# First attention on TensorE: the next sequence's projections moved from before the turns of the probabilities to the end of the slot

### What is the reference?

```python
H = 8; D = 64
qkv = jnp.einsum('bte,fe->btf', x, Wqkv).reshape(B, T, H, 3 * D)
q, k, v = jnp.split(qkv, 3, axis=-1)
q = q + pe; k = k + pe
scores = q k^T / sqrt(D)                  # causal mask
probs = jax.nn.softmax(scores, axis=-1)
out = (probs v) Wo^T

x = x + L0_attn(layernorm(x))             # the stage of the change
x = x + L0_ffn(layernorm(x))              # 8 experts, top 1
x = x + L1_attn(layernorm(x))             # linear attention
x = x + L1_ffn(layernorm(x))              # 8 experts, capacity
```

### What was edited?

In each slot the block that issues `front` for the next sequence moves from behind `values` to the end of the slot, behind `transpose_probs`. Nothing else changes: the programs of VectorE, ScalarE, GpSimd and the DMA queues are the same, and so are all waits.

```diff
                             values(b, u, j - 2)
                     elif within(b, 1, B + 1):
                         values(b - 1, 1 - u, j + 2)
-                    if within(b, 0, B - 1):
-                        for n in range(6):
-                            if SLOT[n] == j:
-                                front(b + 1, 1 - u, n)
                     if j == 2 and within(b, 3, B + 3):
                         if within(b, 0, B + 1):
                             wait(pe, S["res_done"], b - 1)
...
                             transpose_probs(b, j - 1)
                     elif within(b, 1, B + 1):
                         transpose_probs(b - 1, 3)
+                    if within(b, 0, B - 1):
+                        for n in range(6):
+                            if SLOT[n] == j:
+                                front(b + 1, 1 - u, n)
```

### What does the profiler show before the change?

One profiled execution on the slowest core, in us unless ns is written; L12 is line 12 of the kernel. 1 busy time (PEld: TensorE's weight loads), 2 busy tenths in 40 slices (PEclk: granted clock), 3 DMA queues, 4 the chain that ended last, 5 costly groups with the idle time before them and its releaser, 6 DMA issues.

```text
span 767.0 us, 15174 instructions
## 1 busy us (share of the span) xinstructions
PE 567.9 (74%) x3725; PEld 423.0 (55%) x3725; DVE 511.2 (67%) x1910; ACT 402.5 (52%) x1481; POOL 386.0 (50%) x562
## 2 busy tenths in 40 slices
PE   4999999999999989518999289999996101004991
PEld 2677777777777767408999144555554100004781
DVE  3675655576667676657888389999996677203781
ACT  1677777777776766415666246777775100002450
POOL 2354433334565447562555286777776000573774
PEclk9999999999999999958999689999998555555996
DMA  9999993000000000012222400000000000112330
GB/s 329 351 257 248 250 254 75 2 1 1 8 15 9 2 8 20 18 43 59 71 65 58 109 1 1 1 0 0 0 0 1 0 0 0 39 53 61 94 100 18
DMA packets 68800, 50.30 MB, mean 66 GB/s; under 512 B 4696, under 2 KB 65883, under 8 KB 68480
## 3 DMA queue, kind: packets, MB, share of 16 engines
q1 hardware_dynamic: 64192, 41.03, 22.0%
q0 software_dynamic: 4544, 8.54, 3.4%
HBM read 18.45 MB, written 32.01 MB: 66 GB/s over the span
## 4 chain that ended last, share of the span: by engine, by line
PE 39%; DVE 26%; issue 13%; ACT 9%; POOL 6%; DMA 4%; DVEq 2%; SPq 0%; POOLq 0%; ACTq 0%
PE bank L523 6%; DVE num L1366 5%; PE bank L685 5%; PE bank L590 5%; POOL sorted L435 5%; PE bank L693 5%; PE bank L527 4%; PE bank L603 3%; PE bank L555 3%; PE bank L546 3%; ACT pT L852 2%; ACT pr L846 2%; DVE geT L1448 2%; DMA xr<-sorted 2%; ACT pr L844 2%
## 5 line engine op out<-in xcount | busy, mean ns | idle before, releaser
L413 POOL TENSOR_TENSOR pr<-pr,rden 128x256 f32<-128x256 f32 x64 | 39.8, 621 | 146.4 <-DVE rden L1083 144.7
L1074 DVE CUSTOM_DVE_ANT_0 sneg<-bank,cf 128x128 f32<-128x128 f32 (+1 forms) x256 | 76.3, 353 | 48.7 <-PE bank L546 46.4
L435 POOL DMA_INDIRECT sorted<-xt,slots x64 | 63.5, 992 | 80.3 <-DVE slots L1288 62.9
L927 ACT ACTIVATE fnT<-bank 128x128 f32<-128x128 f32 x78 | 22.2, 285 | 130.8 <-PE bank L678 130.8
L844 ACT ACTIVATE pr<-sneg,mneg 128x128 f32<-128x128 f32 x128 | 50.4, 394 | 70.5 <-DVE mneg L1074 70.4
L472 POOL TENSOR_TENSOR arena<-ph,lv 128x1024 f32<-128x1024 f32 x32 | 62.5, 1952 | 28.2 <-DVE ph L1340 28.2
L523 PE MATMUL bank<-nT,wqkv_sb 128*128 128x256 f32 x256 | 71.9, 405 | 0.8 <-ACT nT L879 0.8
L678 PE MATMUL bank<-cf,fn 128*128 128x128 f32 x78 | 24.1, 310 | 64.9 <-DVE fn L1033 63.9
L741 PE MATMUL bank<-arena,cf 128*128 128x512 f32 x128 | 67.7, 612 | 1.8 <-POOL arena L472 1.6
L590 PE MATMUL bank<-pT,vv 128*64 128x256 f32 (+1 forms) x512 | 55.7, 339 | 17.2 <-ACT pT L852 14.1
L685 PE MATMUL bank<-fnT,arena 128*128 128x128 f32 x468 | 68.4, 284 | 0.0
(11 more groups left out here) (217 smaller groups left out, 1428.4 us busy)
## 6 DMA issues: line engine op xcount, KB each, us to landing
sorted<-pad SPq DMA_DIRECT2D x8, 2112.0 KB, 23.4
sorted<-pad SPq DMA_DIRECT2D x2, 2574.0 KB, 25.1
xr<-sorted SPq DMA_DIRECT2D x78, 66.0 KB, 1.9
w_sb<-in_w SPq DMA_DIRECT2D x1, 4624.0 KB, 14.0
xt<-in_x SPq DMA_DIRECT2D x4, 512.0 KB, 8.7
w_sb<-in_w SPq DMA_DIRECT2D x1, 2048.0 KB, 17.8
xt<-x_mid SPq DMA_DIRECT2D x4, 512.0 KB, 5.9
sorted<-xt,slots POOLq DMA_INDIRECT x64, 2.3
```

What stands on the lines that cost most here:

```text
L435: pool.indirect_dma_start(dst, bass.IndirectOffsetOnAxis(ap=slots[:, t:t + 1].bitcast(u32), axis=0), xt[:, t, :], None).then_inc(rs("scatt ...
L1074: ins = dve.tensor_tensor_reduce(sneg[:, h % 4, tb:2 * tb + 1, :].rearrange("p n s -> p (n s)"), Sb[h % 2][:, tb * P:(2 * tb + 1) * P], ma ...
```

### What were the times without the change?

| what | value |
|---|---|
| median of three runs | 774.7 us |
| the profiled execution's own time | 769.39 us |
| its span in the trace | 767.0 us |
| TensorE matmuls, busy | 567.9 us (74%) |
| VectorE, busy | 511.2 us (67%) |
| ScalarE, busy | 402.5 us (52%) |
| GpSimd, busy | 386.0 us (50%) |
| granted TensorE clock, mean | 0.883 |

### What was expected?

The prediction took TensorE to set the pace of the first attention. New waits of 0.9 + 0.7 + 0.7 = 2.3 us a sequence, less about 0.4 us, gave 1.9 us in 15 sequences, 28 us, so 803 us, range 786 to 822.

### Did it help?

Slower: a run takes 3.5% more time than it did.

| | before | after |
|---|---|---|
| median, four runs each | 773.66 us | 799.66 us |
| lowest to highest | 771.88 to 774.74 us | 799.2 to 803.12 us |
| ratio, 95% interval | | 1.0348 (1.031 to 1.0386) |
| the profiled execution, its span | 769.39, 767.0 us | 799.9, 796.5 us |
| TensorE matmuls, busy | 567.9 us | 572.0 us |

The account below looks back on a forecast made before the run.

Parts of the forecast that it names:

- TensorE sets the pace: First attention: TensorE's matmuls are busy 57.97 of 60 us, so its added idle time goes straight into the end time.
- The chain over VectorE and GpSimd: Projection take, 1 / sums, scaling, turns: 2.75 us against 1.85 us of scores and values; waits of 0.9 and 0.7 us.
- ScalarE copies v first: After slot 2, turned probabilities wait for v1: about 1.75 us against 1.05 us until values wants them, 0.7 us more.
- 0.4 us a sequence relieved: Slot 0: the new order relieves waits for copied probabilities, about 0.4 us less a sequence.
- The sum of new waits: Each sequence on TensorE: 0.9 + 0.7 + 0.7 = 2.3 us of added waiting, before relief.
- the 1.9 us a sequence: Net added time of each sequence: 2.3 us of new waits less about 0.4 us relieved.
- 15 equal sequences: First attention: the net 1.9 us a sequence counted alike in 15 sequences, 28 us in all.
- The other side, 771 us: Projections give ScalarE's copies time, removing 4.8 us of waits; other engines hide the chain; faster by over 0.3%: chance 0.07.

### Why was the prediction right?

It said 803 us, range 786 to 822, slower with a chance of 0.88; the kernel took 799.66 us, against 773.66 before (ratio 1.0348, 1.031 to 1.0386).

**Main cause.** The kernel became slower because TensorE, which now issues the next sequence's projection last in each slot, waits in every sequence for results that VectorE and ScalarE hold back behind that projection. With VectorE computing 1 / sums ahead of its take of the projection, ScalarE copying the turned probabilities ahead of v, and TensorE left in the new order, the time fell from 799.66 to 780.41 us, and an undisturbed sequence (one without work of the router's groups) from 20.19 to 18.41 us, its length before the change. The same swaps under TensorE's old order made no difference (775.19 us, ratio 1.0022, 0.9998 to 1.0046).

**TensorE sets the pace, so its idle time is added time.** Right. Between 120 and 180 us it was busy 57.97 of 60 us and is now busy 54.27, at full clock in both.

**The chain over VectorE and GpSimd: 2.75 us against 1.85 us of filling, so a wait of 0.9 us in slot 1 and 0.7 us in slot 0.** Right. The chain, from the start of the scores to the start of the turns, measured 2.63 us and the filling 1.74 us, each about 0.1 us below the estimate. From start to start TensorE lost 0.88 us in slot 1 and 0.76 us in slot 0, where 0.07 us of it is the router rows' turn, which also came to wait for VectorE. With VectorE's order swapped alone the waits ahead of the turns vanished and the kernel took 785.55 us. ScalarE's copies then held slot 1 up for 0.42 us, a bound close behind that the prediction had not named.

**ScalarE copies v first, so copies take 1.75 us where 1.05 us are free, 0.7 us in slot 3.** Right, measured 0.67 us. Both sides were about 0.2 us too large, and this cancels in the difference: the products with v began 1.52 us behind the scores, and 0.85 us in the kernel before. With ScalarE's order swapped alone this wait went, a sequence took 19.51 us and the kernel 794.75 us; with the projections of slot 2 alone moved (q23 and v1) it was the only one to come, and that kernel took 781.74 us. The Trainium skill, page "PSUM — Partial Sum Buffer", section "Engine vs sequencer instructions", states that the queues of ScalarE, VectorE and GpSimd are strict FIFO and that matmuls keep program order. The traces agree: ScalarE stood idle 1.98 us for v1 with turned probabilities ready behind it.

**0.4 us a sequence relieved, of waits for copies in slot 0.** Right in size, wrong in place and source, so partly luck. What came back was 0.45 us: 0.19 us in slot 0, 0.10 us in slot 1 and 0.16 us in slot 2, all of them short waits of at most 0.2 us. The prediction had read its term off the 4.8 us of longer waits in the trace before. Those lie in other sequences (eight waits, up to 1.5 us), and six such waits, 5.9 us together, are there after the change. The sum of new waits, 2.3 us, measured 2.31 us, and the 1.9 us a sequence measured 1.78 us.

**15 equal sequences.** Good enough for the sum (15 x 1.78 = 26.7 us, measured 26.0; the twelve middle sequences grew by 21.1 us, 1.76 us each), but not for the parts. The first sequence has no products with v to fill slot 1, so its turns waited 2.32 us where they had waited 0.40. Sequences that carry the router's group work have less slack than the undisturbed ones. Moving the projections of slot 1 alone (v0 and k01) showed it: 779.92 us, 8.1 us more than before, although an undisturbed sequence kept its 18.41 us. Of the 9.8 us that its trace shows up to the second attention, 3.7 us were lost in the first two sequences, 3.3 us in twelve middle ones (up to 1.0 us in those with group work) and 2.8 us at the end.

**The other side, 771 us: the projections give ScalarE's copies time, and the other engines hide the chain.** It did not come. Copies did gain 0.45 us a sequence in slots 0 to 2, but v's copy, ahead of them, took 0.67 us in slot 3, and nothing hid the chain over VectorE. The listed waits of TensorE for copied probabilities rose from 4.8 to 12.5 us between 60 and 280 us: eleven of 0.60 us in slot 3, and 5.9 us of others.

**What stays open.** Both swaps leave 780.41 us, 7.8 us above the kernel before (772.64 us beside these runs). The traces put it in about equal parts in the first two sequences, in twelve middle ones and at the end of the stage; of the twelve's 2.9 us, 1.8 us lie in the first of them. How much of it is lower clock and how much plain waiting wasn't tried apart.

### What carries over to other kernels?

Moving a producer to the end of its slot on the pacing engine also moves everything that other in-order engines have queued behind its consumer. Before such a move, list for each engine what stands behind the take of that product, and measure the chain from there back to the pacing engine against the work left to fill it. If the move is wanted, swap the consumers too; and check the first and the last rounds by themselves, where the filling work is missing.

### What did the runs show of the hardware?

An idle stretch of TensorE was followed by a lower clock in some executions and by none in others. The first sequence's turns waited 2.32 us in the changed kernel, and the clock stayed at 1.00 behind it; with the projections of slot 1 alone moved the wait was the same 2.32 us, but the next 4.2 us had a granted clock of 0.61, part of them at the lower of its two levels (1.2 in place of 2.4 GHz), and v0 took 1.80 us instead of 1.02. With the orders of both VectorE and ScalarE swapped it was 0.62 after 2.31 us. With ScalarE's order swapped alone, 1.89 us of waiting late in the stage was followed by 3.5 us at 0.51, and the stage's last 27.2 us had 0.67; at the end of the stage this kernel gave back 4 of the 9 us that the removed wait had promised. That the clock alone took them isn't shown. So one and the same wait, 2.32 us in the first sequence, was followed by a fall of the clock in one trace and not in three others. The Trainium skill, page "TensorE: Matmul & The Clock Gate", section "What's actually happening", names the same two levels and gives the lower one for an idle engine; the traces agree with the levels.
